# Identity products in three idle stretches of TensorE, in a decoder layer with routed experts

## The chip, the core and the metric

The kernel runs on one core of a Trainium2 chip. The metric is the device time of one execution, in microseconds (us). The core has TensorE (matrix products, PE in the profile, its weight loads PEld), VectorE (DVE), ScalarE (ACT), GpSimd (POOL) and SyncE (SP), each with a queue of its own that it works through in order, and 16 DMA engines that all queues share. The engines wait for one another by semaphores.

## The reference

A decoder layer for 16 sequences of 100 tokens and 512 features, in f32:

```
x = layernorm(x + self_attention(x))                 # 16 heads of 32, causal
x = layernorm(x + cross_attention(x, context))       # 16 query heads, 4 key heads of 128, 361 context rows
# routed feed-forward: 8 experts, 2 for each token
logits = x @ router_w + router_b
topk_vals, topk_idx = top_k(logits, 2);  w = softmax(topk_vals)
h = silu(x @ expert_w[e] + expert_b[e])              # for the two experts of a token
combined = sum over the two of w * h
y = x + combined @ proj_w + proj_b
x = layernorm(x + norm_w * y / rms(y))
```

## The kernel before

Three phases follow one another: self-attention, cross-attention, and the feed-forward phase (`feed_forward_phase`), the only one that the change touches. f32 operands are split into a high and a low half; a product of two of them is three products of halves (`product3` at line 70, or lines 1543 to 1545 for the experts).

The feed-forward phase has four steps.

Routing. VectorE works out which slot each token takes: 32 tiles (`NJ`) of 128 slots, each tile belonging to one expert. TensorE counts (lines 1508, 1509), waits for `route`, 26, and multiplies 32 pairs of one-hot tables `c_Q` and `c_Z` (line 1515), in four groups of eight, each group waiting for `q_rdy`. The result, in `tok_bank`, is the list of tokens, which VectorE copies out (line 1718).

Gathering. GpSimd fetches the rows of each slot tile from memory by an indirect DMA (line 1843). TensorE transposes them (`transpose_slots`, line 1522, four transposes with `ident_s` as the second operand) into `t_bank[j % 2]`; ScalarE makes the high half (`slots_hi`, line 1585), VectorE the low half (`slots_lo`, line 1729).

Experts. For each slot tile j TensorE does 12 products of 512 columns into `h_bank[j % 2]`, VectorE adds the bias (line 1764), ScalarE does SiLU into `y_s[:, j % 2]` (line 1595), and SyncE writes it to memory (line 1480). ScalarE's order in iteration j is: the high half of tile j+1, for some j a split of a weight piece, then SiLU of tile j. Before SiLU it waits until the write of tile j-2 from the same buffer has landed. SyncE's queue is in program order: weight pieces (line 1465), the picks of each token (line 1476, 1,600 rows of 16 bytes), then the results tile by tile.

Last stage. GpSimd waits until all results are written and gathers two result rows for each token (line 1868), in 13 tiles of 128 tokens. ScalarE weighs the first (line 1606, `weigh_first`), VectorE adds the second (line 1770), TensorE transposes (`transpose_combined`, line 1552), ScalarE and VectorE split again (lines 1612, 1776), and TensorE multiplies by the projection (line 70, 12 products, and lines 1567, 1568 for the bias). ScalarE's order is: weigh tile t+1, then the high half of tile t. After the first weighing SyncE loads the residual (line 1496).

Of the kernel before, what the change touches and what calls it, by code (L numbers as in the profile page):

```python
# [26 lines left out]
P = 128  # L27
# [34 lines left out]
def product3(eng, out, lhi, llo, rhi, rlo, terms, first=True, last=True):  # L62


    mm = None
    n = 3 * len(terms)
    k = 0
    for c in terms:
        for l, r in ((lhi, rhi), (lhi, rlo), (llo, rhi)):
            mm = eng.matmul(out, lhsT=l(c), rhs=r(c), start=first and k == 0, stop=last and k == n - 1)  # L70
            k += 1
    return mm


Head = namedtuple("Head", "bank Wkh Wkl Wvh Wvl ctxr ctxh ctxl pieces w_raw w_hi w_lo ctx_in ctx_hi ctx_lo k_done")
# [23 lines left out]
def self_attention_phase(nc, sem, head, ctxT, x_nat, xT, w_q, w_k, w_v, w_o, Wq, bq, qn_w, kn_w, causal, ident, ident_s, x1_d, q_d):  # L99
# [5 lines left out]
    with ExitStack() as ctx:  # L105
# [143 lines left out]
        def _(pe):  # L249
# [32 lines left out]
            def context_keys(c):  # L282

                pe.wait_ge(head.ctx_lo, c + 1)
                pe.wait_ge(head.w_lo, 2)
                product3(pe, first_key_bank(bank, c)[0:KT, :], lambda i: head.ctxh[:, c, i, :], lambda i: head.ctxl[:, c, i, :],
                         lambda i: head.Wkh[:, i, :], lambda i: head.Wkl[:, i, :], range(DC)).then_inc(head.k_done, 1)
# [5 lines left out]
            def body(i, par, pair):  # L293
# [14 lines left out]
                if front:  # L308

                    pe.wait_ge(xT_lo, pair + 1)  # L310
                    if is_int and i == 0:
                        pe.wait_ge(w_lo, 1)
                    product3(pe, bank[7][0:S, :], lambda c: xTh[:, c, cols], lambda c: xTl[:, c, cols],
                             lambda c: wvh[:, c, :], lambda c: wvl[:, c, :], range(1), last=False)
# [8 lines left out]
                if front:  # L323

                    product3(pe, bank[7][0:S, :], lambda c: xTh[:, c, cols], lambda c: xTl[:, c, cols],
                             lambda c: wvh[:, c, :], lambda c: wvl[:, c, :], range(1, DC),
                             first=False).then_inc(v_done, 1)
# [1032 lines left out]
def feed_forward_phase(nc, sem, bank, stage, rank_set, x2_out, x2_d, y_d, pick_d, expert_w, Ehl, expert_b, proj_w, proj_b, norm_w,  # L1360
# [8 lines left out]
    with ExitStack() as ctx:  # L1369
# [58 lines left out]
        t_bank, h_bank, p_bank = bank[0:2], bank[2:4], bank[2:4]  # L1428
        in_bank, all_bank, tok_bank = bank[5:8]
# [74 lines left out]
        def _(pe):  # L1504
# [3 lines left out]
            pe.matmul(in_bank[0:S, 0:B * E], lhsT=below_s, rhs=flat, start=True, stop=True)  # L1508
            pe.matmul(all_bank[0:S, 0:B * E], lhsT=ones_s[0:S, 0:S], rhs=flat, start=True, stop=True).then_inc(cnt_done, 1)

            pe.wait_ge(route, 26)
            for k in range(2 * B):
                if k % 8 == 0:
                    pe.wait_ge(q_rdy, k // 8 + 1)
                mm = pe.matmul(tok_bank[:, 0:2 * NJ], lhsT=Qs[:, k, :], rhs=Zs[:, k].rearrange("p a j -> p (a j)"), start=k == 0,
                               stop=k == 2 * B - 1)
            mm.then_inc(tok_done, 1)

            def transpose_slots(j):
                pe.wait_ge(xg_in[j % (2 * NG)], 16 * (j // (2 * NG) + 1))  # L1520
                for c in range(DC):
                    mm = pe.transpose(t_bank[j % 2][:, c * P:(c + 1) * P], xg[:, j % (2 * NG), c * P:(c + 1) * P], ident_s[:])  # L1522
                mm.then_inc(gt_done, 1)

            def expert(j):
                return pe.value_load(te_s[0:1, j:j + 1], min_val=0, max_val=E - 1)

            transpose_slots(0)
            e_next = expert(0)
            for j in range(NJ):  # L1530
# [17 lines left out]
            def transpose_combined(t):  # L1548
# [3 lines left out]
                    mm = pe.transpose(t_bank[t % 2][:, c * P:c * P + n], r_s[0:n, 0, t, c * P:(c + 1) * P], ident_s[0:n, 0:n])  # L1552
                mm.then_inc(ct_done, 1)

            pe.wait_ge(h_rdy, NJ)
            pe.wait_ge(pb_split, 3)
            pe.wait_ge(w_lo[0], E - PRE + 2)
# [441 lines left out]
```

## Time and profile before

| | us |
|---|---|
| runs of before, median (lowest to highest) | 1596.74 (1594.62 to 1597.72) |
| own time of the profiled execution | 1593.47 |
| its span | 1591.6 |
| TensorE busy | 1474.6 (93%) |
| VectorE busy | 949.7 (60%) |
| ScalarE busy | 662.4 (42%) |
| mean granted clock of TensorE | 0.968 of full |

The feed-forward phase begins near 1377 us of the span, its first expert product starts at 1401.18, its last at 1510.87, and the last stage's transposes at 1522.12. Busy time is counted by instruction; neighbouring products overlap in the records, so one product's duration (0.40 us for 512 columns at full clock) is longer than the distance between two starts. A row of the timeline gives the start, the busy time of the merged instructions, the engine, the line, the operation, result and operands, and in brackets how long the engine stood idle before and what ended that. A clock of 1.00 is 2.4 GHz, 0.50 is 1.2 GHz.

### The profile page before, as it was taken

The page shows a single profiled execution, that of the slowest core. Times are in us where ns is not written, and L with a number is a line of the kernel's source. Part 1 is how long each engine was busy: PE and PEld are TensorE (multiplying, and loading weights), DVE is VectorE, ACT ScalarE, POOL GpSimd, SP SyncE. Part 2 cuts the span into 40 slices and gives each one's busy share as a digit, 9 for nine tenths or more (in the row PEclk, how much of TensorE's full clock was granted, in tenths as well). Part 3 has the DMA queues.
Part 4 walks back from the last instruction along what each step waited for, and adds up shares of the span by engine and source line. Part 5 has one row for each costly group of instructions (what it writes and reads, how often), then busy time and mean ns, then how long its engine had stood idle before and what let it go on. Part 6 is the DMA issues. An engine that isn't in the chain of part 4 may idle for free. (4 is left out here: it accounts for less than half of the span.)

```text
span 1591.6 us, 27704 instructions
## 1 busy us (share of the span) xinstructions
PE 1474.6 (93%) x8462; PEld 1206.2 (76%) x8462; DVE 949.7 (60%) x3585; ACT 662.4 (42%) x1789; POOL 648.4 (41%) x1000
## 2 busy tenths in 40 slices
PE   6999999999988689999999999999999999489967
PEld 6777877877866478888888888888888887367744
DVE  3666666666666565566655665566555665653457
ACT  4434334334343253444444444444444445343346
POOL 1324324324334364444444444344444443373164
PEclk8999999999999989999999999999999999789988
DMA  6221121121132332121111112111121213375373
GB/s 208 93 85 63 72 91 64 72 86 69 67 117 89 122 112 71 56 59 58 43 60 55 62 36 69 56 59 55 42 61 55 64 37 117 142 207 174 125 235 102
DMA packets 60669, 139.62 MB, mean 88 GB/s; under 512 B 10150, under 2 KB 20746, under 8 KB 59588
## 3 DMA queue, kind: packets, MB, share of 16 engines
q1 hardware_dynamic: 56008, 123.72, 23.5%
q0 software_dynamic: 4576, 14.95, 3.3%
q8 instruction: 31, 0.51, 0.1%
q14 instruction: 54, 0.44, 0.1%
HBM read 94.18 MB, written 44.46 MB: 87 GB/s over the span
## 5 line engine op out<-in xcount | busy, mean ns | idle before, releaser
L1253 POOL TENSOR_TENSOR b_pcarry<-b_half 128x1 f32<-128x1 f32 x173 | 47.6, 275 | 392.1 <-DVE b_rinv L1123 354.4
L1014 ACT ACTIVATE b_probs<-b_probs,b_nmax 100x361 f32<-100x361 f32 x256 | 152.1, 594 | 79.5 <-DVE b_nmax L1117 79.1
L70 PE MATMUL bank<-b_kTh,b_q 128*100 128x362 f32 x512 | 172.4, 337 | 9.3 <-DVE b_kTl L1099 6.0
L1117 DVE CUSTOM_DVE_ANT_0 b_probs<-bank,b_mask 100x361 f32<-100x361 f32 x256 | 135.3, 529 | 52.9 <-issue 45.2
L1278 POOL TENSOR_SCALAR b_probs<-b_probs,b_rinv 100x361 f32<-100x361 f32 x256 | 163.6, 651 | 0.0
L1110 DVE TENSOR_TENSOR b_pTl<-bank,b_pTh 121x400 fp32r<-121x400 f32 x192 | 109.7, 572 | 53.1 <-ACT b_pTh L1009 53.0
L1052 ACT ACTIVATE b_oTh<-bank,b_bv 128x400 fp32r<-128x400 f32 x64 | 38.1, 595 | 233.1 <-PE bank L70 233.1
L1009 ACT ACTIVATE b_pTh<-bank 121x400 fp32r<-121x400 f32 x192 | 96.6, 504 | 85.6 <-PE bank L855 81.3
L855 PE MATMUL bank<-ident,b_probs 100*121 100x100 f32 x768 | 111.3, 268 | 6.4 <-POOL b_probs L1278 5.6
L855 PEld LDWEIGHTS bank<-ident,b_probs 100*121 100x121 f32 x768 | 108.6, 188 | 9.0 <-POOL b_probs L1278 7.1
L70 PE MATMUL bank<-b_Woh,b_oTh 128*100 128x512 f32 x256 | 111.1, 434 | 1.4 <-DVE b_oTl L1181 1.4
L70 PEld LDWEIGHTS bank<-b_kTh,b_q 128*100 128x100 f32 x512 | 85.3, 167 | 29.3 <-issue 14.0
L70 PE MATMUL bank<-a_Wqh,a_x1Th 128*100 128x512 f32 x256 | 100.7, 393 | 2.7 <-DVE a_qn L547 1.5
L70 PE MATMUL bank<-a_Wqh,a_x1Tl 128*100 128x512 f32 x256 | 101.0, 394 | 0.0
L70 PE MATMUL bank<-b_Woh,b_oTl 128*100 128x512 f32 x256 | 100.9, 394 | 0.0
L70 PE MATMUL bank<-b_Wol,b_oTh 128*100 128x512 f32 x256 | 100.9, 394 | 0.0
L70 PE MATMUL bank<-a_Wql,a_x1Th 128*100 128x512 f32 x256 | 100.6, 393 | 0.0
L1181 DVE SCALAR_TENSOR_TENSOR b_oTl<-bank,b_bv,b_oTh 128x400 fp32r<-128x400 f32 x64 | 40.5, 633 | 97.6 <-ACT b_oTh L1052 97.6
L424 ACT ACTIVATE a_probs<-a_probs,a_nmax 100x100 f32<-100x100 f32 x256 | 92.8, 367 | 4.4 <-DVE a_nmax L500 4.4
L627 POOL TENSOR_TENSOR a_probs<-a_probs,a_rinv 100x400 f32<-100x400 f32 x64 | 54.7, 855 | 93.4 <-DVE a_rinv L507 93.3
L70 PE MATMUL bank<-b_Wkh,b_ctxh 128*121 128x512 f32 x192 | 82.2, 428 | 11.3 <-DVE b_kn L1080 8.2
L70 PE MATMUL bank<-b_kTl,b_q 128*100 128x362 f32 x256 | 84.3, 329 | 0.0
(259 smaller groups left out, 3949.4 us busy)
## 6 DMA issues: line engine op xcount, KB each, us to landing
b_q<-q_d SPq DMA_DIRECT2D x64, 400.0 KB, 3.1
q_d<-a_qo SPq DMA_DIRECT2D x62, 400.0 KB, 2.4
b_ctxr<-in_ctxT SPq DMA_DIRECT2D x48, 242.0 KB, 3.9
y_d<-c_y SPq DMA_DIRECT2D x32, 256.0 KB
c_Eraw<-in_expert_w SPq DMA_DIRECT2D x10, 512.0 KB, 7.0
a_stage<-in_Wq SPq DMA_DIRECT2D x4, 1024.0 KB
stage<-in_Wo SPq DMA_DIRECT2D x8, 512.0 KB, 4.4
a_xTr<-in_xT SPq DMA_DIRECT2D x8, 400.0 KB
```

Of the source, the lines that this page charges most:

```text
L70: mm = eng.matmul(out, lhsT=l(c), rhs=r(c), start=first and k == 0, stop=last and k == n - 1)
L424: e = act.activation(probs[:, r, c, :], probs[:, r, c, :], ACT.Exp, scale=-1.0, bias=nmax[:, h:h + 1], accum_out=psums[:, r, c:c + 1])
L627: pool.tensor_tensor(probs[:, r], probs[:, r], rinv[:, r].unsqueeze(2).to_broadcast([S, DC, S]), ALU.mult).then_inc(pn_rdy, 1)
L855: mm = pe.transpose(t_bank[c % 2][0:KT, h * S:(h + 1) * S], probs[:, s % 2, h, c * KT:(c + 1) * KT], ident_s[0:S, 0:S])
L1009: act.activation(pTh[:, c, :], t_bank[c % 2][0:KT, 0:XG * S], ACT.Copy).then_inc(pt_hi, 1)
L1014: act.activation(p, p, ACT.Exp, scale=-1.0, bias=nmax[:, s % 2, h:h + 1], accum_out=psums[:, s % 2, h:h + 1]).then_inc(e_rdy, 1)
L1052: act.activation(oTh[:, kv, :], o_bank[:, 0:XG * S], ACT.Identity, bias=bv_s[:, kv:kv + 1]).then_inc(o_hi, 1)
L1110: dve.tensor_tensor(pTl[:, c, :], t_bank[c % 2][0:KT, 0:XG * S], pTh[:, c, :].bitcast(F32), ALU.subtract).then_inc(pt_lo, 1)
L1117: dve.tensor_tensor_reduce(out=probs[:, s % 2, h, 0:SE], in0=s_bank[h % 2][0:S, 0:SE], in1=mask_s[:], scale=-1.0, scalar=BIG, op0=ALU.add, ...
L1181: dve.scalar_tensor_tensor(out=oTl[:, kv, :], in0=o_bank[:, 0:XG * S], scalar=bv_s[:, kv:kv + 1], in1=oTh[:, kv, :].bitcast(F32), op0=ALU.add,
L1253: pool.tensor_tensor(pcarry[:, k:k + 1], half_s[:, 0:1], half_s[:, 0:1], ALU.add)
L1278: pool.tensor_scalar(p, p, rinv[:, s % 2, h:h + 1], 1.0, ALU.mult, ALU.mult).then_inc(p_rdy, 1)
```

## The change

A helper `keep_busy` issues plain f32 products of the 128 x 128 identity with itself. Their results are never read and no semaphore is raised by them. Each goes into columns of a PSUM bank that are written again, with a fresh start, before anything reads them. They stand at four places in TensorE's queue, each ahead of a wait: 16 after the counting products, one after each of the first three groups of table products, 11 ahead of the first transposes of gathered rows, and 38 after the last expert product: 68 in all. Nothing is removed and no other engine's instructions change.

```
+def keep_busy(pe, out, ident, count):
+
+    for _ in range(count):
+        pe.matmul(out, lhsT=ident[:], rhs=ident[:], start=True, stop=True)
...
             pe.matmul(all_bank[0:S, 0:B * E], lhsT=ones_s[0:S, 0:S], rhs=flat, start=True, stop=True).then_inc(cnt_done, 1)
 
+            keep_busy(pe, tok_bank[:, 0:P], ident_s, 16)
             pe.wait_ge(route, 26)
             for k in range(2 * B):
                 if k % 8 == 0:
+                    if k:
+                        keep_busy(pe, t_bank[0][:, 0:P], ident_s, 1)
                     pe.wait_ge(q_rdy, k // 8 + 1)
...
+            keep_busy(pe, t_bank[0][:, 0:P], ident_s, 11)
             transpose_slots(0)
             e_next = expert(0)
...
+            keep_busy(pe, t_bank[0][:, 0:P], ident_s, 38)
             pe.wait_ge(h_rdy, NJ)
             pe.wait_ge(pb_split, 3)
             pe.wait_ge(w_lo[0], E - PRE + 2)
```

TensorE's queue in routing, before. `c_picked` is the one-hot choice, `c_xg` the gathered rows, `Esplit` the experts' weights:

```order
L1508 MATMUL bank<-c_picked,stage 100x128
L1509 MATMUL bank<-c_picked,stage 100x128
L1515 MATMUL bank<-c_Z,c_Q 128x64 x32
L1522 MATMUL bank<-ident,c_xg 128x128 x4
L1526 TENSOR_LOAD c_te
L1526 ISA x2
```

And the same place in the changed kernel, whose lines are numbered 6 to 11 higher:

```order
L1514 MATMUL bank<-c_picked,stage 100x128
L1515 MATMUL bank<-c_picked,stage 100x128
L78 MATMUL bank<-ident 128x128 x16
L1524 MATMUL bank<-c_Z,c_Q 128x64 x8
L78 MATMUL bank<-ident 128x128
L1524 MATMUL bank<-c_Z,c_Q 128x64 x8
L78 MATMUL bank<-ident 128x128
L1524 MATMUL bank<-c_Z,c_Q 128x64 x8
L78 MATMUL bank<-ident 128x128
L1524 MATMUL bank<-c_Z,c_Q 128x64 x8
L78 MATMUL bank<-ident 128x128 x11
L1531 MATMUL bank<-ident,c_xg 128x128 x4
```

The 32 table products now stand in four groups with an identity product between them, and eleven stand ahead of the first transposes.

TensorE's queue between the last expert and the last stage, in the changed kernel (`c_r` are the combined rows, `c_Phl` the projection); before, the row of line 78 is missing:

```order
L1553 MATMUL bank<-Esplit,c_xgh 128x512
L1554 MATMUL bank<-Esplit,c_xgl 128x512
L1555 ISA
L1555 MATMUL bank<-Esplit,c_xgh 128x512
L78 MATMUL bank<-ident 128x128 x38
L1562 MATMUL bank<-ident,c_r 128x128 x8
```

The transposes of the first two tiles now stand behind 38 identity products.

## Rows read from the trace of the kernel before

**Rows 1.** The page's strip of 40 slices, granted clock of TensorE.

```profile
PEclk8999999999999989999999999999999999789988
```

**Rows 2.** Windows: stretch, length, busy by engine, clock, DMA share, GB/s.

```profile
1374.00:1376.00 2.00, 0.88 (x8) 0.78 (x6) 1.90 (x3) 0.00 (x0) 0.00 (x0) 0.55 0.12 45
...
1404.00:1406.00 2.00, 2.00 (x10) 1.59 (x9) 0.00 (x0) 0.00 (x0) 2.00 (x2) 0.77 0.96 381
...
1514.00:1516.00 2.00, 0.00 (x0) 0.00 (x0) 0.00 (x0) 0.00 (x0) 0.27 (x1) 0.54 0.98 238
...
1526.00:1528.00 2.00, 2.00 (x6) 1.55 (x6) 0.00 (x0) 0.00 (x0) 1.70 (x2) 0.55 1.05 412
```

**Rows 3.** Timeline of TensorE in routing and before the first gathered rows.

```profile
1377.76 0.72 PE L1508 MATMUL bank<-c_picked,stage 100*100 100x128 f32 x2 [2.88 <-POOL c_small L1847]
1378.27 0.63 PE L1509 MATMUL bank<-c_picked,stage 100*100 100x128 f32 x2
1389.31 0.59 PE L1515 MATMUL bank<-c_Z,c_Q 100*128 100x64 bf16 x8 [10.41 <-DVE c_Q L1709]
...
1392.62 0.61 PE L1515 MATMUL bank<-c_Z,c_Q 100*128 100x64 bf16 x8 [0.53 <-DVE c_Q L1709]
1398.56 1.12 PE L1522 MATMUL bank<-ident,c_xg 128*128 128x128 f32 x4 [5.33 <-DMA c_xg<-x_d,c_tok]
```

**Rows 4.** Timeline of TensorE, f32 products of the first projection.

```profile
14.69 5.58 PE L258 MATMUL bank<-a_xTr,a_wq 128*128 128x200 f32 x32
...
39.31 7.48 PE L258 MATMUL bank<-a_xTr,a_wk 128*128 128x200 f32 x32
```

**Rows 5.** Timeline of VectorE at the end of routing.

```profile
1393.46 0.17 DVE L1718 COPY c_tok_f<-bank 128x32 f32<-128x32 f32 x1
```

**Rows 6.** Timeline of TensorE, expert products of slot tiles 0 and 4.

```profile
1401.18 0.79 PE L1543 MATMUL bank<-Esplit,c_xgh 128*128 x1
...
1405.06 0.39 PE L1543 MATMUL bank<-Esplit,c_xgh 128*128 x1
...
1417.18 0.49 PE L1543 MATMUL bank<-Esplit,c_xgh 128*128 x1 [1.13 <-DVE c_xgl L1729]
```

**Rows 7.** Timeline of SyncE, chain of waits, timeline of ScalarE, in time order.

```profile
1404.91 0.37 SPq L1476 DMA_DIRECT2D pick_d<-c_pick_b  x1
...
1407.46 7.66 DMA y_d<-c_y
...
1415.20 0.63 ACT L1595 ACTIVATE c_y<-c_h 128x512 f32<-128x512 f32 x1 [3.11 <-DMA y_d<-c_y]
```

**Rows 8.** Timeline of TensorE around the start of the last stage.

```profile
1510.64 0.40 PE L1544 MATMUL bank<-Esplit,c_xgl 128*128 x1
1510.87 0.40 PE L1545 MATMUL bank<-Esplit,c_xgh 128*128 x1
1522.12 1.09 PE L1552 MATMUL bank<-ident,c_r 128*128 128x128 f32 x4 [10.85 <-DVE c_r L1770]
...
1525.59 1.20 PE L70 MATMUL bank<-c_Phl,c_cTh 128*128 128x512 f32 x2
...
1527.84 0.40 PE L70 MATMUL bank<-c_Phl,c_cTl 128*128 128x512 f32 x1
...
1531.23 0.66 PE L1552 MATMUL bank<-ident,c_r 128*128 128x128 f32 x4 [0.94 <-issue]
```

**Rows 9.** DMA view of 1407.4 to 1411 and of 1411 to 1415.2.

```profile
DMA packets 1016, 1.08 MB, mean 300 GB/s; under 512 B 755, under 2 KB 755, under 8 KB 1016
...
DMA packets 1254, 0.91 MB, mean 217 GB/s; under 512 B 942, under 2 KB 942, under 8 KB 1254
```

**Rows 10.** Timeline of ScalarE, weighing of tile 2.

```profile
1529.67 0.72 ACT L1606 ACTIVATE c_r<-c_r,c_pick 128x512 f32<-128x512 f32 x1 [5.21 <-issue]
```

**Rows 11.** Timeline of TensorE in the first phase, and a window of it.

```profile
32.10 0.55 PE L343 MATMUL bank<-ident,a_probs 100*100 100x100 f32 x4 [0.89 <-POOL a_probs L627]
...
33.00:34.00 1.00, 0.46 (x3) 0.46 (x4) 0.18 (x1) 1.00 (x6) 0.49 (x1) 0.50 0.00 0
```

More of the change, by code:

```diff
@@ L72, in product3, with keep_busy @@
     return mm
+def keep_busy(pe, out, ident, count):
+    for _ in range(count):
+        pe.matmul(out, lhsT=ident[:], rhs=ident[:], start=True, stop=True)
 Head = namedtuple("Head", "bank Wkh Wkl Wvh Wvl ctxr ctxh ctxl pieces w_raw w_hi w_lo ctx_in ctx_hi ctx_lo k_done")
@@ L1509, in _ @@
             pe.matmul(all_bank[0:S, 0:B * E], lhsT=ones_s[0:S, 0:S], rhs=flat, start=True, stop=True).then_inc(cnt_done, 1)
+            keep_busy(pe, tok_bank[:, 0:P], ident_s, 16)
             pe.wait_ge(route, 26)
@@ L1513, in _ @@
                 if k % 8 == 0:
+                    if k:
+                        keep_busy(pe, t_bank[0][:, 0:P], ident_s, 1)
                     pe.wait_ge(q_rdy, k // 8 + 1)
@@ L1526, in expert @@
                 return pe.value_load(te_s[0:1, j:j + 1], min_val=0, max_val=E - 1)
+            keep_busy(pe, t_bank[0][:, 0:P], ident_s, 11)
             transpose_slots(0)
@@ L1553, in transpose_combined @@
                 mm.then_inc(ct_done, 1)
+            keep_busy(pe, t_bank[0][:, 0:P], ident_s, 38)
             pe.wait_ge(h_rdy, NJ)
```

## The prediction

> **What bounds the kernel now.** The own time of the profiled execution is 1593.47 us: 1591.6 of span and 1.87 around it. The runs have a median of 1596.74, so the profiled one was 3.3 quicker, and I work out the change against 1593.47 and then lay it on 1596.74.
>
> I read the strips of the page first. TensorE is busy 93% of the span, and its granted clock has two weak places late in the kernel [rows 1]. The windows view gives their edges. The clock is at its lower level, 1.2 GHz, from a little after 1374 until 1404.9, and again from 1514.2 until 1527.8 [rows 2]. It fell each time after TensorE had had little or nothing to do, and came back only after some microseconds of real products. Then I took the timeline of TensorE in both places, to see what stands in the idle stretches: 10.4 us before the first routing products of the one-hot tables, three gaps of about 0.5, 5.3 before the first gathered rows, 10.85 between the last expert and the last stage [rows 3, 8]. The change puts 68 identity products into these stretches. The question is therefore whether what follows them at the full clock ends earlier, and whether anyone was waiting for that end. For the second I read the chain of waits and the timelines of ScalarE, SyncE and the DMA queues.
>
> **What an identity product costs.** None is in this trace. Nearest are the f32 products of the first projection, 128 columns of weights and 200 moving ones: 32 records in 5.58 us at 2.4 GHz and in 7.48 where most of it ran at 1.2 GHz [rows 4]. Two records make one product, so a product is 0.35 us; with 128 of 200 columns 0.22 at the full clock, and twice that, 0.44, at the lower one. From above: the two routing products of 128 moving columns take 1.14 us together at the lower clock, start of the first to end of the last, 0.57 each [rows 3], and half of it, 0.285, is my upper end for the full clock. I take 0.22 and 0.44, since the weight loads are hidden in the long run of records. The upper ends stay for the range.
>
> **Routing, 16 products and then one in each of three gaps.** Sixteen take at most 16 x 0.57 = 9.1 us and start at 1378.9; VectorE's table is there at 1389.31, so 10.4 are free [rows 3]. Cost nothing. The three single ones, 0.44 to 0.57, stand in gaps of 0.46 and 0.53: late by 0.1 at worst in the last group. The last table product ends at 1393.23 and VectorE only picks the result up at 1393.46, after work of its own [rows 5], which covers that. No identity product stands between the last table product and its semaphore. Cost nothing; if VectorE's cover were gone, 0.1.
>
> **Eleven before the first gathered rows.** They begin about 1393.2 and take 11 x 0.44 = 4.8 us, to 1398.1; the rows are there at 1398.56 [rows 3]. At 0.57 they end at 1399.5, 0.9 late. Queued behind them on TensorE are the first transposes, for which ScalarE and VectorE wait. If the clock is then at 2.4 GHz, the transposes save about 0.4 of their 1.12 us. The ten expert products from 1401.18 to 1405.06 are nine intervals in 3.88 us, 0.43 each, against 0.23 at the full clock [rows 6, 8]: 9 x 0.2 = 1.8. Together 2.2 us earlier, at most.
>
> Who is next? TensorE stands still for 1.13 us before 1417.18 [rows 6]. It waits for VectorE's low half, that for ScalarE's high half, and ScalarE is held in SiLU until 1415.20 because it must not overwrite result tile 0 before that has been written out [rows 7]. The write is issued at 1407.46 and takes 7.66 us, and this hop is on the chain of waits. What stands ahead of it in SyncE's queue is fixed by the program: four weight pieces and, at 1404.91, the write of the picks, 25 KB in pieces of 16 bytes. From 1407.4 to 1415.2 some 1,700 packets of under 512 bytes went through [rows 9], which is about the picks' 1,600 rows of 16 bytes. These are issued on the clock of the gathers and not on TensorE's. So if result 0 is ready 2.2 us sooner, it gets in line sooner behind the same picks and lands at the same 1415.1. I take 0 of the 2.2; the ends are 0 and 2.2, and the nearest row is the hop of 7.66 itself. TensorE's stop of 1.13 then becomes 3.3 us. The same slack swallows the possible 0.9 of delay.
>
> **Thirty-eight before the last stage.** They start at 1511.1 with the full clock and take 38 x 0.22 = 8.4 us, to 1519.5 (38 x 0.285 = 10.8, to 1521.9). The first combined tile is there at 1522.12, so nothing is pushed [rows 8]. From 1519.5 to the first real product at 1525.59 TensorE then has two groups of four transposes. In the first phase the clock was at 1.2 GHz by 33 us while groups of four transposes were all that TensorE did [rows 11], so I expect it to fall once more before the products, or early in them. Held, it would save the transposes' 0.4 and, in the products from 1525.59 to 1527.84, 2.25 minus 5 x 0.23 = 1.1 us: 1.5 together.
>
> The Trainium skill, "TensorE: Matmul & The Clock Gate", section "Part 4: PE-mode transpose", says that transposes do not count as TensorE work for the full clock. By that rule the tail's 1.5 is not to be had; without it, it is. The row at 33 us agrees with the rule.
>
> But 1.5 would reach nobody either. After the first tile's products TensorE idles 0.94 us, until 1531.23 [rows 8]. ScalarE sits 5.21 us before it weighs tile 2 at 1529.67 [rows 10]; the only thing it can wait for there are tile 2's gathered rows, and the DMA engines are full from 1524 on (share 1.02 and 1.05 [rows 2]). Its high half of tile 1 stands behind that in its own queue. The gathers start when the last results are written, and no part of the change moves that. I take 0, bounds 0 and 0.4: had all 14 products of the tile run at 0.43, they would end at 1531.6, 0.4 past 1531.23, and other executions may do so.
>
> **The sum**: 0 + 0 + 0 + 0 against 1593.47. On the median of the runs I give the change the 0.4 of the executions whose clock comes back later than in this one: 1596.74 - 0.4 = 1596.3 us. Both stretches would show more clock and less time at half speed, and the end would not move.
>
> **Rivals.** About 0.2% (3.2 us) is what a measurement of this kernel can tell from no change.
>
> Faster: the landing of result 0 follows its issue. Then the 2.2 us at the experts arrive in full, and 0.4 to 1.5 at the tail: 1594.1 down to 1593.0. For it: the chain of waits goes through the cold products into that write. Against it: the small packets ahead of it [rows 9], and the same chain shows the tail held by other work.
>
> Slower: the identity products do not hold the clock in the tail, so that the 38 run mostly at 0.44. 38 x 0.44 = 16.7 us ends at 1527.8, 5.7 after the combined tile is ready; minus the slack of 0.9 that is 4.8 late, and the following tiles go at TensorE's pace and make up nothing: 1601.5. It decides from (1522.12 - 1511.1)/38 = 0.29 us for each product. For it: from 39.31 on TensorE was busy with dense f32 products and still ran part of them at half the clock, which the 7.48 against 5.58 shows [rows 4]. Against it: the same kind of product kept the full clock from 14.69 on, and here they begin with it.
>
> A little slower: the stop of 3.3 us before 1417.18 lets the clock fall. In the profile it has fallen 2.9 us after the last product once (1511.27 to about 1514.2) [rows 2, 8]. Price: about as long at half speed as the stretch after 1401.18, 3.88 - 2.07 = 1.8 us: 1598.1.
>
> The change does not do what it says, that is the first expert products still run at 1.2 GHz, because two transpose groups of 1.12 us stand between the eleven and them: the time is the forecast's.
>
> **How the numbers follow.** Forecast, with the last case in it: 0.64. Faster rival: 0.20. Slower rival: 0.08. Fall before 1417: 0.08. Faster by over 0.2% needs under 1593.5: half of the faster rival, and 0.1 for a forecast that sits in a lucky set of runs, 0.20. Slower by over 0.2% needs over 1600: the slower rival, and 0.04 from the others, 0.12. Same: 0.68. The range goes from 1592.8, under the end of the faster rival, to 1600.0; what it leaves out is the slower rival and the tails.
>
> **What would show it.** In the changed profile: 136 records of the identity products; the granted clock at 1.0 shortly after 1511 until about 1520; each product at 0.22 us at full clock. Right on the experts: result 0's write is issued up to 2.2 us earlier and takes up to 10 us, ScalarE's SiLU still starts at 1415, TensorE's stop before that expert is near 3.3. Right on the tail: TensorE's idle time before the third transposes grows from 0.94, and ScalarE weighs tile 2 at the same distance from the last write. Wrong would be a write of result 0 that lands as much earlier as it is issued, or transposes of the last stage that start right behind the 38.

## The result and the profile after

The changed kernel is slower. On one chip the kernel after has a median of 1597.34 us in 20 runs (1593.29 to 1601.07), the kernel before 1592.26 in 20 runs (1589.53 to 1598.0); the ratio is 1.0028, 95% interval [1.0017, 1.0039]. I had forecast 1596.3 on a median of 1596.74, that is no change; the 1596.74 was the median of the first three of these 20 runs of before. Laid on it, the ratio gives 1601.2 us, above the upper end of the range, 1600.0. The profiled execution of after has a span of 1596.6 us against 1591.6.

The timeline of TensorE of after in routing and at the experts (start, duration, line, tiles; in brackets the idle time before and what ended it):

```profile
1376.71 0.72 PE L1514 MATMUL bank<-c_picked,stage 100*100 100x128 f32 x2 [2.88 <-POOL c_small L1858]
1377.64 4.84 PE L78 MATMUL bank<-ident 128*128 128x128 f32 x32
...
1392.00 3.46 PE L78 MATMUL bank<-ident 128*128 128x128 f32 x22
1397.67 0.65 PE L1531 MATMUL bank<-ident,c_xg 128*128 128x128 f32 x4 [2.20 <-DMA c_xg<-x_d,c_tok]
...
1416.74 0.49 PE L1553 MATMUL bank<-Esplit,c_xgh 128*128 x1 [2.17 <-DVE c_xgl L1740]
```

These answer to [rows 3, 6]. The first sixteen products take 4.84 us, begin at half speed and end at full; the eleven take 3.46, and TensorE then waits another 2.20 for the gathered rows. The windows of after (busy time by engine, granted clock, DMA share, GB/s) show what that does to the clock:

```profile
1416.00:1418.00 2.00, 1.26 (x5) 1.03 (x6) 2.00 (x3) 0.81 (x1) 1.88 (x2) 0.87 0.52 154
1418.00:1420.00 2.00, 2.00 (x6) 1.61 (x5) 0.82 (x2) 1.64 (x3) 1.96 (x1) 0.50 0.36 136
...
1522.00:1524.00 2.00, 0.71 (x4) 0.42 (x4) 0.75 (x1) 0.02 (x1) 1.39 (x3) 0.83 0.68 168
...
1528.00:1530.00 2.00, 2.00 (x6) 1.52 (x6) 0.00 (x0) 0.00 (x0) 1.70 (x2) 0.50 1.04 402
...
1540.00:1542.00 2.00, 2.00 (x7) 1.53 (x6) 1.93 (x5) 2.00 (x5) 1.55 (x2) 0.59 0.01 2
```

It stood at 1.0 before tile 4 and fell at about 1417.5, just behind the stop ahead of that tile (0.87, then 0.50). It stood at 1.0 over the 38 products and until about 1523.3, was at 0.50 over most of the first tile's products, and fell once more at about 1540.4. SyncE and ScalarE around result 0, two timelines:

```profile
1405.97 5.19 SPq L1486 DMA_DIRECT2D y_d<-c_y  x1
...
1414.76 0.63 ACT L1606 ACTIVATE c_y<-c_h 128x512 f32<-128x512 f32 x1 [4.16 <-DMA y_d<-c_y]
```

The write of result 0 was issued at 1405.97, and SiLU of tile 2 still had to wait until 1414.76, 38.05 us after the first routing product; before it was 37.44 [rows 3, 7]. Now the tail, TensorE first, then ScalarE and VectorE:

```profile
1511.76 8.64 PE L78 MATMUL bank<-ident 128*128 128x128 f32 x76
1522.90 0.71 PE L1562 MATMUL bank<-ident,c_r 128*128 128x128 f32 x4 [2.49 <-issue]
...
1531.35 0.39 PE L1579 MATMUL bank<-c_pbl,c_ones_r 1*128 1x512 f32 x1
1532.52 0.66 PE L1562 MATMUL bank<-ident,c_r 128*128 128x128 f32 x4 [0.78 <-DVE c_r L1781]
...
1538.71 0.66 PE L1562 MATMUL bank<-ident,c_r 128*128 128x128 f32 x4 [1.87 <-DVE c_r L1781]
```

```profile
1530.96 0.72 ACT L1617 ACTIVATE c_r<-c_r,c_pick 128x512 f32<-128x512 f32 x1 [5.77 <-issue]
...
1536.53 0.63 ACT L1629 ACTIVATE c_junk<-c_u 128x512 f32<-128x512 f32 x1 [4.37 <-DVE c_u L1795]
...
1532.38 0.68 DVE L1787 TENSOR_TENSOR c_cTl<-bank,c_cTh 128x512 fp32r<-128x512 f32 x1
1535.81 0.69 DVE L1795 TENSOR_TENSOR c_u<-bank,c_xg 128x512 f32<-128x512 f32 x1 [2.74 <-remote]
1537.90 0.75 DVE L1781 SCALAR_TENSOR_TENSOR c_r<-c_r,c_pick 128x512 f32<-128x512 f32 x1 [1.40 <-ACT c_r L1617]
```

The row to read is VectorE's addition of the residual of tile 0 at 1535.81 (line 1795). The last product it waits for has its record at 1531.35 and 0.39 long, so it ended at 1531.74. VectorE was free from 1533.07 and idle for 2.74 us more. ScalarE's square follows at 1536.53, its weighing of the next tile behind that, VectorE's combining at 1537.90, and TensorE's transposes of that tile start at 1538.71 after a stop of 1.87 us. In the profile of before the same addition had no such stop. Its product ended at 1530.29, VectorE had the combining and the split of later tiles to do and went on to the addition without a stop; a signal up to 1.4 us late would not show there. TensorE and VectorE of before:

```profile
1529.91 0.38 PE L1568 MATMUL bank<-c_pbl,c_ones_r 1*128 1x512 f32 x1
...
1531.69 0.68 DVE L1784 TENSOR_TENSOR c_u<-bank,c_xg 128x512 f32<-128x512 f32 x1
```

The 5.0 us between the two spans split like this (from [rows 3, 8] and the rows above, before and after): until the first routing product 1377.76 and 1376.71, 1.05 less; from there to the first transposes of the last stage 144.36 and 146.19, 1.8 more; from these to the end of the span 69.5 and 73.7, 4.2 more. I use the last two lengths, called **middle** and **tail**, for all runs below.

The 4.2 of the tail have two parts. Counted from the first transposes, after is 0.5 us behind before at the transposes of tile 2, 2.4 at those of tile 3 and 4.2 at those of tile 4. The step to 2.4 is the stop of 1.87 us. The last 1.8 are the products of tile 2, which ran partly at half speed, because the clock fell again at about 1540.4, just behind that stop. The profiles of e1 and e8 below show the same stop with such a fall, and the tails of the three are 73.7 to 74.4; where the signal was late and no such fall followed (p1, e5, e9), the tail is 70.4 to 70.6.

### The profile page after: what moved, and what is told of

Same layout as the page of the kernel before. It is cut to its first block and busy times, and to the rows that moved or that the text cites. A ratio compares the mean times of both kernels' runs of the same rounds, so it can differ in the third digit from the quotient of the medians.

```text
span 1596.6 us, 27976 instructions
## 1 busy us (share of the span) xinstructions
PE 1493.0 (94%) x8598; PEld 1224.3 (77%) x8598; DVE 950.3 (60%) x3585; ACT 662.1 (41%) x1789; POOL 648.0 (41%) x1000
```

## The experiments

All ratios are against the kernel before on the same chip, run beside it. The last column says how long after the end of its record the signal of tile 0's product in the last stage was seen by VectorE, unless it names another. "On time" means that nobody was seen to wait for a signal of TensorE whose record had ended over 0.1 us before; VectorE's own work before it can hide more, up to 1.4 us in before.

| run | ratio, 95% interval | middle | tail | signals of the last stage |
|---|---|---|---|---|
| before (profile) | | 144.4 | 69.5 | on time |
| after | 1.0028 [1.0017, 1.0039] | 146.2 | 73.7 | 4.1 us late |
| e1_tail_only | 1.0016 [1.0003, 1.0029] | 147.0 | 74.0 | 5.2 late |
| e2_route_only | 1.0004 [0.9993, 1.0015] | 148.6 | 69.7 | on time |
| e3_thin | 1.0041 [1.0026, 1.0055] | 150.0 | 71.3 | 1.9 late |
| e4_eleven_only | 1.0007 [0.9995, 1.0020] | 148.3 | 69.2 | on time |
| p1_probe_after | 1.0012 [0.9996, 1.0028] | 145.4 | 70.6 | 2.0 late |
| e5_x2b_late_after | 1.0033 [1.0016, 1.0049] | 147.0 | 70.4 | 0.8, then 3.7 late |
| e6_x2b_late_before | 0.9987 [0.9973, 1.0002] | 144.0 | 69.5 | on time |
| e7_tail_20 | 0.9990 [0.9977, 1.0002] | 144.1 | 68.8 | on time |
| e8_late_20 | 1.0033 [1.0019, 1.0048] | 148.3 | 74.4 | 4.7 late |
| e9_wide_38 | 1.0029 [1.0013, 1.0045] | 147.9 | 70.5 | 3.5 late (transposes of tile 2) |
| e10_tail20_x2b | 1.0001 [0.9990, 1.0011] | 144.6 | 69.2 | on time |
| e11_all20_x2b | 1.0004 [0.9990, 1.0019] | 146.0 | 69.6 | tile 0 on time, tile 1 1.9 late |
| e12_tail_28 | 1.0007 [0.9993, 1.0022] | 146.8 | 69.4 | on time |
| e13_hold | 1.0050 [1.0029, 1.0071] | 144.8 | 76.1 | 5.0 late; transposes of tiles 0 and 1 2.9 and 10.1 |
| e14_calm | 1.0041 [1.0025, 1.0056] | 144.8 | 72.2 | on time |
| e15_calm_before | 1.0031 [1.0014, 1.0047] | 145.1 | 74.4 | on time |
| e16_beside | 1.0013 [1.0002, 1.0024] | 149.1 | 70.7 | tile 0 on time, transposes of tile 2 1.5 late |
| e17_beside_wide | 1.0016 [0.9999, 1.0034] | 144.4 | 70.6 | tile 0 on time, transposes of tile 2 1.5 late |

Middle and tail are each of one execution, and the executions of one kernel are some us apart; I rest on them only where they repeat over kernels.

**Parts alone.** e1 keeps only the 38, e2 only routing and the eleven, e4 only the eleven:

```diff
# e1_tail_only             # e2_route_only                        # e4_eleven_only
-keep_busy(..., 16)        -keep_busy(pe, ..., ident_s, 38)       -keep_busy(..., 16)
-keep_busy(..., 1)                                                -keep_busy(..., 1)
-keep_busy(..., 11)                                               -keep_busy(..., 38)
```

> Only the 38 identity products after the last expert stay. Clock theory (the identity products move the falls of TensorE's clock onto work that is waited for): the clock now falls about 3 us after the 38 end and stays low over the first tile's real products, so this kernel carries most of the loss of the changed one, +3 us (+0.2%) over the kernel before. Rival, the routing site costs it all through the longer stop before the fifth expert tile: +0. Rival, the extra instructions as such cost it: about 38/68 of +4.5, +2.5.

> The 16, the three single ones and the 11 stay, the 38 go. Clock theory: the stop before the fifth expert tile grows to 2 to 3 us and the clock falls there in part of the executions: +1.5 us. Rival, routing costs it all: +4.5. Extra instructions: +2. What I forecast (everything swallowed): 0.

> Only the 11 products ahead of the first gathered rows stay. Clock theory: they start at 1.2 GHz, end just about when the rows are there, and the clock comes up before or in the first expert products; the stop before the fifth expert tile grows: between 0 and +1.5 us. If the 16 and the single ones do the harm, this one shows 0.

Measured: 1.0016, 1.0004 and 1.0007. The 38 alone are slower than before; the other parts can't be told from it. The twelve runs of e1 fall into two groups, six from 1590.8 to 1591.5 and six from 1594.6 to 1603.9, so what the 38 cost may happen in some executions and not in others. That is a guess from twelve runs: before spreads too (1588.1 to 1596.4). The profiled execution of e1 is the slowest of its twelve.

**Thin products.** e3 has all 68, of one moving column each:

```diff
-        pe.matmul(out, lhsT=ident[:], rhs=ident[:], start=True, stop=True)
+        pe.matmul(out[:, 0:1], lhsT=ident[:], rhs=ident[:, 0:1], start=True, stop=True)
```

> All 68 products stay as instructions, but each moves 1 column of the identity instead of 128 (so their result is another one, in columns that nothing reads). Extra-instructions theory: as slow as the changed kernel, +4.5 us. Clock theory: TensorE is nearly idle in the stretches as before, the clock falls where it fell before, 0 to +0.5.

This test failed: the row of 38 thin products took longer, not less. A row of it from the timeline of TensorE, and two from the windows:

```profile
1511.88 12.67 PE L78 MATMUL bank<-ident 128*128 128x1 f32 x76
```

```profile
1512.00:1514.00 2.00, 2.00 (x21) 2.00 (x20) 1.61 (x3) 0.63 (x1) 0.00 (x0) 1.00 0.16 55
...
1516.00:1518.00 2.00, 2.00 (x11) 2.00 (x11) 0.00 (x0) 0.00 (x0) 1.20 (x2) 0.50 0.86 329
```

12.67 us for 38 products is 0.33 each, but that is a mean over two clocks: it fell to 0.50 at about 1515.8, with the weight loads as busy as the products. At full clock 2 us held 21 records of them, as many as of the products with 128 columns in after (21 from 1514 to 1516); at half clock they held 11. So it is the clock that made them longer, and the fewer columns saved nothing. They ran past the first combined rows and pushed the transposes, and 1.0041 says nothing on the number of instructions.

**Where VectorE waits.** p1 sets three one-column memsets on VectorE around the two waits ahead of tile 0's residual:

```diff
+                if t == 0:
+                    dve.memset(small[:, 1:2], 0.0)
                 dve.wait_ge(p_done, t + 1)
+                if t == 0:
+                    dve.memset(small[:, 2:3], 0.0)
                 if t % 3 == 0:
                     dve.wait_ge(x2_in[t // 3], 16)
+                if t == 0:
+                    dve.memset(small[:, 3:4], 0.0)
```

> The kernel after (all four places), with three one-column memsets on DVE in the residual of tile 0: one ahead of its wait for the last stage's product of tile 0, one between that wait and the wait for the load of the residual rows x2a, one behind both. In the profile of after this addition stood 2.7 us idle until 1535.81, though the product ended at 1531.7. Theory 1 (the load x2a lands late): first and second memset run at once behind the split of tile 1 and at the product's end (about 1532), the third 2.5 us or more later. Theory 2 (DVE's own instructions come late): the idle time stands ahead of the first memset, and the three follow each other closely. Theory 3 (the product's signal comes late): idle between the first and the second. Time within 0.2% of the kernel after, some 1.003 of the kernel before.

TensorE's last product of tile 0, then the timeline of VectorE:

```profile
1529.48 0.39 PE L1579 MATMUL bank<-c_pbl,c_ones_r 1*128 1x512 f32 x1
...
1530.29 0.06 DVE L1793 MEMSET c_small<- 128x1 f32 x1
1531.91 0.69 DVE L1801 TENSOR_TENSOR c_u<-bank,c_xg 128x512 f32<-128x512 f32 x1 [1.56 <-issue]
1531.93 0.06 DVE L1796 MEMSET c_small<- 128x1 f32 x1
```

The product ended at 1529.87. The first memset ran at 1530.29, so VectorE's instructions were there; the second ran at 1531.93 together with the third, so the load was there too. What came late was the signal of the product: theory 3. The trace also holds the moments at which a semaphore was raised, where it did not lose them. For the products of the last stage (end of the record, moment raised, in us):

```
kernel            tile 0             tile 1             transposes of tile 2
after             1531.74  1535.79   1536.84  1536.86   1533.18  1536.51
e1_tail_only      1535.03  1540.27   1540.12  1540.47   1536.45  1540.33
p1_probe_after    1529.87  1531.87   1534.11  1534.86   1530.46  1534.72
e10_tail20_x2b    1526.32  1526.33   1530.35  1530.36   (lost)
e14_calm          1528.69  1528.70   1532.72  1532.73   1529.27  1529.29
```

In after, the signals of three pieces of work that ended 1.4 and 3.7 us apart were raised within 1.1 us. TensorE's records went on in between, the raising was held back and then let go. The fourteen products of tile 1 stand between the last two of these signals and take 3.66 us by their records. They can't be done in the 0.35 us between 1536.51 and 1536.86, so it isn't the products that were late. The Trainium skill, "Perfetto Trace Analysis", section "Tensor Engine Instruction (MATMUL, LD_WEIGHTS)", says that a matmul's end is estimated and that its semaphore goes up only once PSUM has acknowledged the writes; a record can therefore look done while its signal is outstanding, and the rows agree with that.

**The loads of x2b.** e5 and e6 issue them after three weighed tiles, with and without the identity products:

```diff
-            sp.wait_ge(r_w1, 1)
+            sp.wait_ge(r_w1, 3)
```

> The kernel after, with the four loads of x2b issued when three tiles of results are weighed instead of one, so that they don't run beside the gathers of tiles 1 to 4. If the loss of after sits in the residual of tile 0 waiting inside that transfer burst, the wait of 2.7 us goes and the time falls by 2 to 4 us against after, to about 1.000 to 1.001 of the kernel before. If the burst has nothing to do with it (the loss is in the clock before expert tile 4 and in the later transposes), the ratio stays at 1.002 to 1.004.

> The kernel before with the same late loads of x2b and no identity products, the control of the other run. ACT's weighing of tile 2 waited 5.21 us with the gathers at a DMA share of 1.04; if the loads of x2b are what slows the gathers, this is 1 to 3 us faster than before (0.998 to 0.999); if the gathers are bound by POOL's issue (one issue each 1.0 us) it is the same as before.

The loads aren't the cause: e5 stays at 1.0033. VectorE's wait grew shorter, but TensorE's signals were still late, 3.7 us at the transposes of tile 2. e6 can't be told from before. (The gathers are issued 1.25 us apart in the trace of before, not 1.0 as I had written.)

**How many.** e7 has 20 in the tail and e12 28:

```diff
-            keep_busy(pe, t_bank[0][:, 0:P], ident_s, 38)
+            keep_busy(pe, t_bank[0][:, 0:P], ident_s, 20)
```

> The kernel after with 20 identity products instead of 38 ahead of the last stage, so that they end at about 1516.5 and the rows for the first transposes are waited for over 5 us. If what costs in the tail is that the transposes run after the products or that their instructions crowd the fetch, the loss shrinks by half or more (ratio 1.001 to 1.002). If the loss is the shift of everything by the number of instructions or the clock before expert tile 4, the ratio stays near 1.003.

> The kernel after with 28 identity products in the tail: they end about 5 us ahead of the first transposes, between the 20 (6.3 us, ratio 0.999) and the 38 (2.5 us, ratio 1.0028). If it is the place that costs (TensorE busy up to the gathers' burst, its clock high into the first transposes) the ratio lies between, 1.000 to 1.002; if there is a step, it stands at one end.

0.9990 with 20, 1.0007 with 28, 1.0028 with 38. TensorE in e7, and VectorE's residual of tile 0:

```profile
1505.83 4.52 PE L78 MATMUL bank<-ident 128*128 128x128 f32 x39
1516.68 1.08 PE L1562 MATMUL bank<-ident,c_r 128*128 128x128 f32 x4 [6.33 <-DVE c_r L1781]
...
1524.78 0.40 PE L1579 MATMUL bank<-c_pbl,c_ones_r 1*128 1x512 f32 x1
...
1525.54 0.68 DVE L1795 TENSOR_TENSOR c_u<-bank,c_xg 128x512 f32<-128x512 f32 x1
```

The 20 end at 1510.35, and TensorE is idle for 6.33 us ahead of the transposes. The product of tile 0 ends at 1525.18; VectorE goes on without a stop. With routing and the eleven in both, the loss of after comes with the last 18 products. Where between 20 and 38 it begins these three don't tell: the interval of e12 overlaps both others.

**Number or place.** e8 has 20 products as well, but behind the writes of the last results; e9 has 38 of 512 columns, half the instructions in the same time:

```diff
# e8_late_20
+            for slot in y_out:
+                pe.wait_ge(slot, 16 * NJ // 2)
+            keep_busy(pe, t_bank[0][:, 0:P], ident_s, 20)
# e9_wide_38
+            for _ in range(38):
+                pe.matmul(t_bank[0][:], lhsT=xgh[:, 0, 0, :], rhs=xgh[:, 0].rearrange("p c t -> p (c t)"), start=True, stop=True)
```

> The kernel after, with 20 identity products instead of 38 in the tail, and these only after the last expert results are written (about 1515), so that they end where the 38 did, about 3 us ahead of the transposes, with the clock held. Five profiles with 38 (after, tail only, thin, the probe, late x2b) showed TensorE's signal of the last stage's first product raised 0.75 to 5.2 us after the product's end; the profile with 20 products that ended at 1510.3 showed none. Theory A (the place: TensorE busy at the start of the gathers, clock high into the first transposes): this one loses as after does, ratio 1.002 to 1.004. Theory B (the number of instructions between the last expert product and the last stage): this one costs no more than with 20 early, ratio 0.998 to 1.001, and its signals are raised within 0.1 us.

> The kernel after, with 38 products of 512 columns of c_xgh in the tail instead of the 38 identity products: about the same time (0.24 us each, some 9.1 us) in half as many matmul and weight load records (38 instead of 76). Theory A (the place and the activity): ratio as after, 1.002 to 1.004. Theory B (the number of instructions): as with 20 identity products (40 records), 0.998 to 1.001.

Both are as slow as after, 1.0033 and 1.0029: theory A, as to the place. TensorE and VectorE in e8:

```profile
1517.03 6.33 PE L78 MATMUL bank<-ident 128*128 128x128 f32 x40 [3.81 <-DMA y_d<-c_y]
1524.24 0.63 PE L1562 MATMUL bank<-ident,c_r 128*128 128x128 f32 x4 [0.88 <-DVE c_r L1783]
...
1532.73 0.39 PE L1581 MATMUL bank<-c_pbl,c_ones_r 1*128 1x512 f32 x1
...
1540.78 0.66 PE L1562 MATMUL bank<-ident,c_r 128*128 128x128 f32 x4 [2.79 <-DVE c_r L1783]
...
1537.88 0.69 DVE L1797 TENSOR_TENSOR c_u<-bank,c_xg 128x512 f32<-128x512 f32 x1 [3.66 <-remote]
```

The same 20 as in e7, now 3.81 us after the last expert product and until 1523.36, 0.88 ahead of the transposes, bring back the late signal (3.66 idle on VectorE, product ended at 1533.12) and the stop before tile 3.

**Clock or signal.** e13 keeps TensorE busy on through the start of the last stage:

```diff
-            keep_busy(pe, t_bank[0][:, 0:P], ident_s, 38)
+            keep_busy(pe, t_bank[0][:, 0:P], ident_s, 44)
             ...
             transpose_combined(0)
             for t in range(NT):
+                if t < 2:
+                    keep_busy(pe, (t_bank, p_bank)[t][1][:, 0:P], ident_s, 8 + 2 * t)
                 if t + 1 < NT:
                     transpose_combined(t + 1)
```

> The kernel after with more identity products: 44 instead of 38, 8 more between the first two tiles' transposes and 10 behind the first tile's products, so that TensorE is busy until the third tile's transposes. If what costs is the clock's fall over the first products (half speed from 1524 to 1530 in after), this one holds it: the product of tile 0 takes 4.0 us instead of 5.4 and the ratio falls to 1.000 to 1.001. If it costs that TensorE is busy beside the gathers (late signals), more of it costs at least as much: 1.003 to 1.006, with the residual of tile 0 late by 3 us or more.

The slowest of all, 1.0050, though the clock was held. Two windows, then TensorE's timeline and the one row of ScalarE that matters:

```profile
1524.00:1528.00 4.00, 4.00 (x20) 2.86 (x19) 0.75 (x1) 0.72 (x1) 3.09 (x4) 1.00 1.03 388
1528.00:1532.00 4.00, 1.58 (x8) 0.81 (x6) 0.00 (x0) 0.00 (x0) 1.34 (x2) 1.00 1.04 360
```

```profile
1521.37 0.66 PE L1562 MATMUL bank<-ident,c_r 128*128 128x128 f32 x4 [0.23 <-DVE c_r L1783]
...
1526.94 0.38 PE L1581 MATMUL bank<-c_pbl,c_ones_r 1*128 1x512 f32 x1
1527.25 1.16 PE L78 MATMUL bank<-ident 128*128 128x128 f32 x8
1528.62 0.27 PE L78 MATMUL bank<-ident 128*128 128x128 f32 x1 [0.21 <-issue]
1530.02 0.27 PE L78 MATMUL bank<-ident 128*128 128x128 f32 x1 [1.13 <-issue]
1530.73 0.37 PE L78 MATMUL bank<-ident 128*128 128x128 f32 x1 [0.44 <-issue]
1531.42 0.27 PE L78 MATMUL bank<-ident 128*128 128x128 f32 x1 [0.32 <-issue]
1532.12 1.57 PE L78 MATMUL bank<-ident 128*128 128x128 f32 x8 [0.43 <-issue]
...
1532.18 0.60 ACT L1625 ACTIVATE c_cTh<-bank 128x512 fp32r<-128x512 f32 x1 [5.39 <-remote]
```

The first tile's products ran at full clock, 1523.60 to 1527.32, 3.7 us against 5.4 in after. Then identity products, which wait for nothing, came singly: 1528.62, 1530.02, 1530.73, 1531.42, with idle time between that nothing in the profile explains, in a stretch with a clock of 1.00 and a DMA share of 1.04. With the weight loads between them it is one instruction each 0.70 us. And ScalarE's high half of tile 1, which waits only for the transposes that ended at 1522.03, started at 1532.18. So TensorE's signals can be 10 us late, and TensorE itself be held, and both end as the transfers ebb (DMA share 0.48 from 1532 to 1536). So holding the clock over tile 0's products did not win the loss back, and what came with it were later signals. Nor does the late signal need a clock that is still high at the first transposes: in p1 it had fallen 0.16 us ahead of them, and the signal was 2.0 us late.

**Fewer transfers at a time.** e14 is after, e15 before, with gathers of three tiles ahead instead of five and the late loads of x2b:

```diff
-            for t in range(5):
+            for t in range(3):
                 gather_results(t)
...
-                if t + 5 < NT:
-                    gather_results(t + 5)
+                if t + 3 < NT:
+                    gather_results(t + 3)
```

> The kernel after with fewer transfers at a time in the last stage: gathers of 3 tiles ahead instead of 5, and the loads of x2b after three weighed tiles. If TensorE's signals are late because the transfers saturate (DMA share 1.04), the lateness of tile 0's residual (2.7 us in after) is gone and the ratio falls to that of the same kernel without identity products. If not, the loss of 0.3% against it stays.

> The kernel before with the same fewer transfers at a time and no identity products, the control of the run ahead. Same as before (0.998 to 1.001) if the gathers of five tiles ahead bring nothing; slower by 0.1 to 0.5% if TensorE then waits for gathers in the steady part.

The fewer gathers cost 0.3% by themselves (e15). With the 38 on top it is 1.0041 against 1.0031. The difference is 0.1%, but the scatter of the twelve runs of each leaves room for anything from about -0.2% to 0.3%, so the times don't show that the loss of 0.28% has gone. What the profile shows is that the signals in e14 are raised 0.01 to 0.02 us after the ends (table above), and VectorE waits for nothing else. TensorE, VectorE, and a window:

```profile
1528.28 0.40 PE L1579 MATMUL bank<-c_pbl,c_ones_r 1*128 1x512 f32 x1
...
1528.72 0.69 DVE L1795 TENSOR_TENSOR c_u<-bank,c_xg 128x512 f32<-128x512 f32 x1 [3.26 <-PE bank L1579]
```

```profile
1528.00:1532.00 4.00, 4.00 (x19) 2.80 (x19) 1.87 (x3) 1.82 (x4) 0.00 (x0) 1.00 1.04 387
```

The transfers were not calm, only later: the DMA share was 0.85 from 1524 to 1528 and 1.04 in this window, in which tile 0's product and tile 2's transposes were signalled at once. So a DMA share over 1 does not make signals late by itself; e7 shows the same (product ended at 1525.18, DMA share 1.04 from 1524 to 1526, no stop).

**Only beside the gathers.** e16 is before with the 8 and 10 products of e13 and none ahead of the last stage, e17 the same with products of 512 columns:

> The kernel before with identity products only beside the gathers: 8 between the first two tiles' transposes of the last stage and 10 behind the first tile's products, none ahead of them. With these and 44 more ahead (ratio 1.005) TensorE issued one instruction in 0.70 us from 1528.1 to 1532.1 beside a DMA share of 1.04, though none of them waits. Backlog theory (TensorE's signals and records queue up beside saturated transfers, more instructions, more queue): with a short queue from before this shows a smaller stall, ratio 1.000 to 1.003. Clock theory: TensorE at half speed as in before, the additions cost their own time where they delay transposes, at most 1 us: 1.000 to 1.001.

> The same with 18 products of 512 columns of c_xgh instead (a record each instead of two). Backlog theory: at most what the run ahead costs, half of it if the number of records counts; if the matmul work itself counts, as much or more.

1.0013 and 1.0016, with tails of 70.7 and 70.6 against 69.5. e17 can't be told from before, and e16 barely. The late signal shows in small: tile 0's signal is on time, the transposes of tile 2 are signalled 1.5 us late in both, and ScalarE waits for them. In e16:

```profile
1529.75 0.60 PE L1558 MATMUL bank<-ident,c_r 128*128 128x128 f32 x4
...
1531.82 0.60 ACT L1620 ACTIVATE c_cTh<-bank 128x512 fp32r<-128x512 f32 x1 [1.45 <-PE bank L1558]
```

The transposes' record ends at 1530.35. So products beside the gathers make a signal late by themselves, in one profile each, and half as many instructions (e17) do as much; with 44 more ahead of the last stage it was 5 and 10 us (e13). The middle of 149.1 in e16 is not their doing, since nothing differs from before up to there: it shows how far one execution can lie from another.

**A better version?** e10 is before with 20 in the tail and the late loads of x2b, e11 the same with routing and the eleven:

```diff
# e10_tail20_x2b
+            keep_busy(pe, t_bank[0][:, 0:P], ident_s, 20)
-            sp.wait_ge(r_w1, 1)
+            sp.wait_ge(r_w1, 3)
```

> The kernel before with only 20 identity products in the tail and the loads of x2b issued when three tiles are weighed. If the two small gains seen apart (0.999 and 0.9987, neither sure) are real and add up, the ratio is 0.997 to 0.998 and this beats both kernels; if they were noise, 1.000.

> The same with the identity products in routing and ahead of the first gathered rows as well (16, 3 and 11). Theory of the stop: these bring nothing where the stop ahead of expert tile 4 grows by what they gain, and cost 1.7 us in each execution where the clock falls in that stop: 0.5 to 2 us slower than the run with the tail's 20 alone. If they are worth their 1 to 2 us, it is that much faster.

1.0001 and 1.0004: the small gains of e6 and e7 don't add up, they were noise or too small to tell. Nothing here beats the kernel before. The profile of e11 has one thing more. TensorE had paused 6.54 us ahead of the first transposes, and still the product of tile 1, which ended at 1532.61, was seen 1.9 us late by VectorE:

```profile
1534.55 0.69 DVE L1795 TENSOR_TENSOR c_u<-bank,c_xg 128x512 f32<-128x512 f32 x1 [2.43 <-remote]
```

So a pause made late signals rarer here and did not rule them out.

**The stop before expert tile 4.** Every profile has it, so the runs also bear on the rival called a little slower. The clock fell in or just behind that stop in 9 of the 12 profiles that have the routing products and in 2 of the 7 that have neither these nor the eleven. With it the middle is longer: 145.4 to 150.0, against 144.0 to 145.1 in the eight that show no fall there. Yet e2, e4 and e11 are within 0.1% of before in their medians, so in the medians nothing of either is left; that the earlier full clock at the first experts and the fall cancel out would fit, but no run separates them.

## Why the prediction was wrong

I forecast no change, and the kernel became slower by more than any term of the sum allowed.

*Cost of an identity product.* Right: 38 in 8.64 us are 0.227 each, forecast 0.22. In the middle 11 took 3.46 us, 0.31 each, partly at full clock.

*Routing and the eleven, cost 0 and gain 0.* The mechanism was right. Counted from the first routing product, the write of result 0 was issued 0.4 us sooner (29.26 against 29.70), and SiLU of tile 2 went on 0.6 us later. TensorE's stop went from 1.13 to 2.17 us (forecast 3.3), since the first experts gained less: the clock had fallen again at about 1400.4 and was back at about 1403.8. What I held at 8 in 100, that the clock falls in the longer stop, happened in this profile and costs about 1.1 us from the first product of tile 4 to the last expert product (94.8 against 93.7 us). Its chance was too small, but it isn't the measured loss: with the same products there and 20 in the tail the ratio is 0.9990.

*Thirty-eight in the tail, "I take 0, bounds 0 and 0.4".* This is the step that failed. The links that I named held: the 38 ended at 1520.4 (forecast 1519.5), nothing was pushed, the clock fell before the first products, and ScalarE's weighing of tile 2 came at 1530.96. One sign did not come: TensorE's idle time before the third transposes did not grow from 0.94 but was 0.78, since the first products gained nothing. But I reasoned that work in an idle stretch that ends before the next work can only be neutral, and bounded the loss by slower products alone. I treated a signal of TensorE as raised when its record ends. The runs showed it 1.9 to 10 us late, at one place or another of the first tiles, in all eight profiles in which TensorE had worked up to 2.6 us or less before the transposes and the gathers ran as in before (after, e1, e3, p1, e5, e8, e9, e13), and on time in e14, the one with fewer gathers. After a pause of 4.6 us or more it was on time in e7, e10 and e12, as far as the traces show it, but 1.9 us late in e11. The term that I put at nothing is that wait with the stop and the fall of the clock behind it: 4.2 us in the profile of after. The whole loss is 0.28% in the median.

*The slower rival* named another mechanism (products at half speed), which did not occur. *The faster rival* did not occur either.

*The gain of a held clock, 1.5 us, "would reach nobody".* It reached nobody in e13, which held it: the products of tile 0 took 3.7 us instead of 5.4, and those of tile 1 ended 11.5 us after them (1527.32 and 1538.77). The late signals alone would have swallowed it there. But ScalarE weighed tile 2 at 1526.07, 7.35 us after the first transposes against 7.55 before [rows 8, 10], so the pace of the gathers held as I had argued.

**What stays open.** What holds TensorE's signals. The rows show that it is large where work right ahead of the last stage meets full transfers, that it isn't the number of instructions (e9), and that in e13 TensorE itself was let through one instruction in 0.70 us. Many moments at which semaphores were raised are missing from the traces in just these stretches, in before as well: 17 of 27 between 1525 and 1539, against 7 of 171 between 1540 and 1580. The Trainium skill, "NOTIFIC — the notification-queue block", section "7.1 Overflow: three behaviours, one of which stalls the engine", says that the block which writes such records always pushes back on its producers inside rather than lose one; that would fit held instructions and signals, but no run here shows it, and the missing moments don't follow from it. Each timed execution is listed with a granted clock, so none is known to be free of that recording; whether the loss is there without it stays open. Why 20 products are harmless at 1506 to 1510 (e7) and the same 20 at 1517 to 1523 are not (e8), though the DMA share reaches 1.0 only later in both (from 1520 in e7, from 1526 in e8), no theory here explains. That the late signal is the whole of the 0.28% is not shown either. It is read from one execution of each kernel, in e5 and e9 the tail of that execution is only 1 us longer than before, and e14 against e15 leaves room for none of the loss as for all of it.

## What to carry to other kernels

Filling idle time of TensorE isn't free because nobody waits for the filler: look at what starts at its end. Test a filler in two lengths and at two places; here 20 products that ended 6.3 us ahead of the next stage cost nothing, the same 20 ending 0.9 us ahead cost 0.33%, and 38 cost 0.28%. And where an engine stands idle though its producer's record has ended, ask when the signal was raised, not when the record ended; a tiny instruction between two waits tells which of them is late.

## What the runs showed of the hardware

- TensorE's signals were raised up to 10.1 us after the end of the record (e13, transposes of tile 1), and instructions without a wait were issued one in 0.70 us, beside a DMA share of 1.04. At the same share the signals of e14 were raised 0.01 to 0.02 us after the ends.
- In long rows of f32 products with 128 by 128 weights, one moving column was no cheaper than 128: at full clock 21 records in 2 us of either (e3 and after), with the weight loads fully busy.
- The clock fell just behind a stop of 2.17 us (after, before tile 4) and stayed in one of 3.19 in e7, so the length of a stop alone does not tell. The stop from the timeline of TensorE in e7, and the two windows from it on:

```profile
1411.90 0.50 PE L1553 MATMUL bank<-Esplit,c_xgh 128*128 x1 [3.19 <-DVE c_xgl L1740]
```

```profile
1410.00:1412.00 2.00, 0.10 (x1) 0.10 (x1) 0.93 (x2) 1.98 (x3) 1.84 (x2) 1.00 0.75 244
1412.00:1414.00 2.00, 2.00 (x9) 1.64 (x10) 1.50 (x2) 0.47 (x1) 1.98 (x2) 1.00 0.09 33
```
